# Four edits to a fused graph network kernel: a split last product, biases on four row groups, and two reorderings

## What was changed

- The last product (GCN3B) was made in two column halves of 512, each copied out and stored. It is now made in pieces of 512, 256 and 256 columns, in three banks, with three copies (VectorE, ScalarE, VectorE) and three stores.
- `b_parts` and `sel` get a fourth group of rows. Bias products of columns 0 to 511 use rows 0 to 43, those of columns 512 to 1023 rows 64 to 107, instead of rows 0 to 75 for both. This takes one more load of the biases, two more ScalarE copies and one more VectorE subtraction at the start.
- The row sums follow the whole of K2 instead of its sixth chunk, and VectorE adds K2's bias ahead of copying them out.
- ScalarE's casts of O's first two chunks stood ahead of the exponentials. One now follows the sixteen exponentials, the other the second copy of the transposed probabilities.

```diff
-SR, BR = 76, 76
+SR, BR, ROWS = 108, 76, 44
+LAST = FILL[GCN3A, 1]
+ENDS = ((FILL[GCN3B, 0], 0, HB), (FILL[GCN3B, 1], HB, HB + F), (LAST, HB + F, D))
@@ sync
-                    for p in (0, 32, 64):
+                    for p in (0, 32, 64, 96):
                         sp.dma_start(b_raw[p:p + 12, :], biases).then_inc(biases_loaded, 16)
...
-            for j in range(2):
-                sp.wait_ge((left_ready, right_ready)[j], 1)
-                sp.dma_start(out[:, hcols(j)], x[:, hcols(j)]).then_inc(stored, 16)
+            for e, (_, left, right) in enumerate(ENDS):
+                sp.wait_ge(end_ready[e], 1)
+                sp.dma_start(out[:, left:right], x[:, left:right]).then_inc(stored, 16)
@@ scalar
-            a.activation(sel[:, :, :], sel_f, ACT.Copy).then_inc(sel_ready, 1)
+            step(a.activation(sel[:, :, :], sel_f, ACT.Copy))
+            for p in (0, 32):
+                a.activation(sel[64 + p:64 + p + 12, :, :], sel_f[p:p + 12], ACT.Copy).then_inc(sel_ready, 1)
...
-            weights_hi(BEFORE[O] + 2)
             a.activation(early[:, :], eps[:, :], ACT.Exp)
             for p in range(4):
                 act.wait_ge(max_ready, p + 1)
                 for hh in range(4 * p, 4 * p + 4):
                     a.activation(S[:, hh, :], S[:, hh, :], ACT.Exp, bias=nmax[:, hh:hh + 1],
                                  accum_out=rsum[:, 0, hh:hh + 1]).then_inc(exp_ready, 1)
+                if p == 3:
+                    weights_hi(BEFORE[O] + 1)
             for p in range(4):
                 b = wait_full((f"probsT{p // 2}", p % 2))
                 a.activation(PT[:, 4 * p:4 * p + 4, :], tview(b, N), ACT.Copy).then_inc(drained[b], 1)
+                if p == 1:
+                    weights_hi(BEFORE[O] + 2)
...
-            b = wait_full((GCN3B, 1))
-            a.activation(x[:, hcols(1)], psum[b][0:N, :], ACT.Copy).then_inc(right_ready, 1)
+            (b, n), left, right = ENDS[1]
+            act.wait_ge(full[b], n)
+            a.activation(x[:, left:right], psum[b][0:N, 0:F], ACT.Copy).then_inc(end_ready[1], 1)
@@ vector
-            v.tensor_tensor(b_parts[32:44, :], b_raw[32:44, :], b_parts[32:44, :].bitcast(f32), ALU.subtract)\
-                .then_inc(bias_lo, 1)
+            for p in (32, 96):
+                v.tensor_tensor(b_parts[p:p + 12, :], b_raw[p:p + 12, :], b_parts[p:p + 12, :].bitcast(f32),
+                                ALU.subtract).then_inc(bias_lo, 1)
...
+            biased_out("k2T", K2, k2T)
             b = wait_full(("rowsum", 0))
             for p in (0, 32):
                 step(v.tensor_copy(rs[p:p + 12, :], psum[b][0:12, 0:N]))
...
-            biased_out("k2T", K2, k2T)
...
-            b = wait_full((GCN3B, 0))
-            v.tensor_copy(x[:, hcols(0)], psum[b][0:N, :]).then_inc(left_ready, 1)
+            for e in (0, 2):
+                (b, n), left, right = ENDS[e]
+                dve.wait_ge(full[b], n)
+                v.tensor_copy(x[:, left:right], psum[b][0:N, 0:right - left]).then_inc(end_ready[e], 1)
@@ tensor
-                        lhs, rows = sel[:, i, :], SR
-                    ins = t.matmul(psum[b][0:N, 0:cols], lhs, b_parts[0:rows, j * HB:j * HB + cols], start=opens,
+                        rows = slice(64 * j, 64 * j + ROWS)
+                        lhs = sel[rows, i, :]
+                    ins = t.matmul(psum[b][0:N, 0:cols], lhs, b_parts[rows, j * HB:j * HB + cols], start=opens,
...
-            whole(K2, "kT", kT, 4, 6)
+            whole(K2, "kT", kT, 4)
             pe.wait_ge(A23_ready, 1)
             b = refill(("rowsum", 0))
             t.matmul(psum[b][0:12, 0:N], bcol[:, :], A2T[:, :], start=True, stop=True).then_inc(full[b], 1)
-            whole(K2, "kT", kT, 6)
...
-            for j in range(2):
-                b = FILL[GCN3B, j][0]
+            for (b, _), left, right in ENDS:
...
-                        ins = t.matmul(psum[b][0:N, :], lhs[:, 2, k, :], rhs[:, r, hcols(j)], start=False,
-                                       stop=(k == 1 and n == 2))
+                        ins = t.matmul(psum[b][0:N, 0:right - left], lhs[:, 2, k, :], rhs[:, r, left:right],
+                                       start=False, stop=(k == 1 and n == 2))
                 ins.then_inc(full[b], 1)
```

More of the change, by code:

```diff
@@ L98, in gnn_kernel @@
         h = sb("h", [N, D])
-        ev = sb("ev", [N, 2, D])
+        ev_all = sb("ev", [P, 2, D])
+        ev = ev_all[0:N]
         a_hi = sb("a_hi", [P, 3, KC, N], f32r)
@@ L118, in gnn_kernel @@
         y = ev[0:N, 0, :]
-        b_parts = sb("b_parts", [BR, D], f32r)
-        b_raw = ev[0:BR, 1, :]
+        b_parts = sb("b_parts", [SR, D], f32r)
+        b_raw = ev_all[0:SR, 1, :]
         sel = sb("sel", [SR, 12, N], f32r)
@@ L199, in gnn_kernel @@
         pool_step, dve_step, act_step = sem("pool_step"), sem("dve_step"), sem("act_step")
-        left_ready, right_ready, stored = sem("left_ready"), sem("right_ready"), sem("stored")
+        end_ready = [sem(f"end_ready{e}") for e in range(3)]
+        stored = sem("stored")
         x_kept = sem("x_kept")
@@ L242, in _ @@
                     load(turn * RAW + r, r)
-            for j in range(2):
-                sp.wait_ge((left_ready, right_ready)[j], 1)
-                sp.dma_start(out[:, hcols(j)], x[:, hcols(j)]).then_inc(stored, 16)
-            sp.wait_ge(stored, 32)
+            for e, (_, left, right) in enumerate(ENDS):
+                sp.wait_ge(end_ready[e], 1)
+                sp.dma_start(out[:, left:right], x[:, left:right]).then_inc(stored, 16)
+            sp.wait_ge(stored, 48)
         @block.gpsimd
@@ L360, in _ @@
             act.wait_ge(sel_f_ready, 1)
-            a.activation(sel[:, :, :], sel_f, ACT.Copy).then_inc(sel_ready, 1)
-            act.wait_ge(biases_loaded, 48)
+            step(a.activation(sel[:, :, :], sel_f, ACT.Copy))
+            for p in (0, 32):
+                a.activation(sel[64 + p:64 + p + 12, :, :], sel_f[p:p + 12], ACT.Copy).then_inc(sel_ready, 1)
+            act.wait_ge(biases_loaded, 64)
             a.activation(b_parts[:, :], b_raw, ACT.Copy).then_inc(bias_hi, 1)
@@ L568, in _ @@
             v.tensor_copy(C[:, 0, :], psum[b][0:N, 0:N]).then_inc(drained[b], 1)
-            dve.wait_ge(act_step, 3)
+            dve.wait_ge(act_step, 4)
             v.scalar_tensor_tensor(ews[:, 3, :], ew, 0.0, ews[:, 2, :], ALU.max, ALU.add)
@@ L701, in bias @@
                             wait_drained(("rowsum", 0))
-                        lhs, rows = rs[:, :], BR
+                        lhs, rows = rs[:, :], slice(0, BR)
                     else:
-                        lhs, rows = sel[:, i, :], SR
-                    ins = t.matmul(psum[b][0:N, 0:cols], lhs, b_parts[0:rows, j * HB:j * HB + cols], start=opens,
+                        rows = slice(64 * j, 64 * j + ROWS)
+                        lhs = sel[rows, i, :]
+                    ins = t.matmul(psum[b][0:N, 0:cols], lhs, b_parts[rows, j * HB:j * HB + cols], start=opens,
                                    stop=False)
@@ L991, in _ @@
             t.matmul(psum[b][0:12, 0:N], bcol[:, :], A2T[:, :], start=True, stop=True).then_inc(full[b], 1)
-            whole(K2, "kT", kT, 6)
-            pe.wait_ge(sel_ready, 1)
-            pe.wait_ge(bias_lo, 1)
+            pe.wait_ge(sel_ready, 2)
+            pe.wait_ge(bias_lo, 2)
             bias(V2)
@@ L1058, in _ @@
             bias(GCN3A)
-            residual(GCN3B, 3, opens=True)
+            for e, ((b, n), left, right) in enumerate(ENDS):
+                pe.wait_ge(drained[b], n - 1)
+                pe.wait_ge(x_kept, 3 + min(e, 1))
+                t.matmul(psum[b][0:N, 0:right - left], ident[:, :], x[:, left:right], start=True, stop=False)
             pe.wait_ge(scaled, 3)
@@ L1074, in _ @@
             ins.then_inc(full[b], 1)
-            bias(GCN3B, opens=False)
+            for e, ((b, _), left, right) in enumerate(ENDS):
+                rows = slice(64 * min(e, 1), 64 * min(e, 1) + ROWS)
+                settle(t.matmul(psum[b][0:N, 0:right - left], sel[rows, GCN3B, :], b_parts[rows, left:right],
+                                start=False, stop=False))
             wait_drained((GCN3A, 0))
```

## What the kernel has to compute

```
# layer 0: attention over 16 heads of 64, with a mask from the edges
q, k, v    = h @ wq.T + bq, h @ wk.T + bk, h @ wv.T + bv
q2, k2, v2 = q @ wiq.T + biq, k @ wik.T + bik, v @ wiv.T + biv
attn = softmax(q2 k2 / 8 + mask)            # per head, 96 x 96
x = x + (attn v2) @ wo.T + bo
# layer 1: two mean-aggregating layers       x = x + sage(relu(sage(h)))
# layer 2: one normalized graph convolution  x = x + A2 (h @ W.T + b)
# layer 3: 1024 -> 256 -> 1024               x = x + A3 (relu(A3 (h @ W1) + b1) @ W2) + b2
```

## Baseline

| What | us |
|---|---|
| Median of three runs | 190.36 (190.32 to 191.83) |
| Profiled execution, its own time | 189.06 |
| Its span on the core | 187.3 |
| TensorE matmul busy | 175.6 (94%) |
| VectorE busy | 96.2 (51%) |
| ScalarE busy | 67.3 (36%) |
| The chain that ended last: TensorE, DMA, VectorE, ScalarE | 72%, 13%, 7%, 5% |

### Its profile

How to read it: one execution, slowest core, us unless ns; L and a number is a source line. 1 busy time by engine, 2 the same in 40 slices (tenths; PEclk the granted TensorE clock), 3 DMA queues, 4 the chain that set the end, 5 groups by cost and what they waited for, 6 DMA issues and landing times.

```text
span 187.3 us, 5560 instructions
## 1 busy us (share of the span) xinstructions
PE 175.6 (94%) x2474; PEld 136.0 (73%) x2474; DVE 96.2 (51%) x155; ACT 67.3 (36%) x113; POOL 8.6 (5%) x28
## 2 busy tenths in 40 slices
PE   7899989999999959987999999999999999999983
PEld 3687989999999847643566489999676773776661
DVE  5418500322407363437789640003899975995831
ACT  3524400000000030298487040004797763791511
POOL 7820000000000000000000000000000000000000
PEclk9999999999999999996999999999999999999999
DMA  4999999999989986767099904999999999200002
GB/s 142 351 351 356 422 416 425 416 401 408 394 327 313 371 269 215 310 273 290 14 387 332 385 5 161 394 397 383 353 366 416 418 425 422 89 3 0 0 0 84
DMA packets 8657, 53.79 MB, mean 287 GB/s; under 512 B 1142, under 2 KB 1174, under 8 KB 2876
## 3 DMA queue, kind: packets, MB, share of 16 engines
q1 hardware_dynamic: 8636, 53.46, 74.3%
HBM read 53.06 MB, written 0.39 MB: 285 GB/s over the span
## 4 chain that ended last, share of the span: by engine, by line
PE 72%; DMA 13%; DVE 7%; ACT 5%; issue 1%; SPq 1%; DVEq 0%; ACTq 0%
PE bank L816 34%; PE bank L741 24%; DMA raw<-in_weights 13%; PE bank L902 3%; PE bank L1071 2%; PE bank L1088 2%; PE bank L717 2%; PE bank L849 2%; ACT w_hi L323 1%; PE bank L1016 1%; PE bank L705 1%; ACT late L376 1%; DVE stats L464 1%; DVE stats L476 1%; DVE x L473 1%
## 5 line engine op out<-in xcount | busy, mean ns | idle before, releaser
L816 PE MATMUL bank<-turned,raw 128*64 128x96 f32 x1792 | 78.5, 247 | 0.9 <-DMA raw<-in_weights 0.5
L816 PEld LDWEIGHTS bank<-turned,raw 128*64 128x64 f32 x1792 | 74.9, 137 | 3.5 <-issue 1.2
L435 DVE TENSOR_TENSOR w_lo<-raw,w_hi 128x1024 fp32r<-128x1024 f32 x36 | 41.7, 1219 | 19.2 <-ACT w_hi L323 19.1
L323 ACT ACTIVATE w_hi<-raw 128x1024 fp32r<-128x1024 f32 x36 | 35.4, 1049 | 30.5 <-DMA raw<-in_weights 30.5
L741 PE MATMUL bank<-w_hi,a_hi 128*96 128x512 f32 x64 | 21.4, 401 | 0.0
L741 PE MATMUL bank<-w_lo,a_hi 128*96 128x512 f32 x64 | 20.9, 393 | 0.0
L741 PE MATMUL bank<-w_hi,a_lo 128*96 128x512 f32 x64 | 20.3, 393 | 0.0
L456 DVE TENSOR_TENSOR turned<-bank,packed_i 128x384 f32<-128x384 f32 x12 | 6.7, 557 | 24.0 <-PE bank L816 23.6
L370 ACT ACT_TABLE_LOAD x1 | 1.3, 1283 | 45.7 <-DVE deg L588 45.7
L741 PEld LDWEIGHTS bank<-w_hi,a_hi 128*96 128x96 f32 x64 | 9.9, 161 | 5.7 <-DVE w_lo L435 1.5
L741 PEld LDWEIGHTS bank<-w_hi,a_lo 128*96 128x96 f32 x64 | 10.3, 161 | 4.5
(11 more groups left out here) (163 smaller groups left out, 138.5 us busy)
## 6 DMA issues: line engine op xcount, KB each, us to landing
raw<-in_weights SPq DMA_DIRECT2D x45, 1024.0 KB, 7.1
raw<-in_weights SPq DMA_DIRECT2D x10, 512.0 KB, 9.4
x<-in_x SPq DMA_DIRECT2D x2, 192.0 KB, 2.6
out_x<-x SPq DMA_DIRECT2D x2, 192.0 KB, 2.1
ev<-in_biases SPq DMA_DIRECT2D x3, 48.0 KB
packed_i<-in_packed SPq DMA_DIRECT2D x1, 45.5 KB, 8.1
side_bias<-in_side SPq DMA_DIRECT2D x1, 32.0 KB, 9.0
late<-in_edge_rows SPq DMA_DIRECT2D x1, 13.0 KB
```

The costliest lines, as they stand in the source:

```text
L323: a.activation(w_hi[:, s % RING, :], raw[:, u % RAW, c, :], ACT.Copy).then_inc(hi_ready, 1)
L435: v.tensor_tensor(w_lo[:, s % RING, :], raw[:, u % RAW, c, :], w_hi[:, s % RING, :].bitcast(f32), ALU.subtract).then_inc(raw_used[u % RAW], 1)
L816: ins = t.matmul(psum[b][lo:lo + P // 2, n * N:(n + 1) * N], raw[:, u % RAW, c, col:col + P // 2], tile[:, k, :], start=False, stop=stop a ...
```

## Expected

TensorE was taken to bound the kernel nearly everywhere (94% busy), except twice around the softmax. Savings of 5.6 + 0.3 + 0.2 - 0.2 = 5.9 us from 190.36 gave 184.4 us, range 183.0 to 186.4.

## Measured

New time over old: 0.9673, so faster.

The changed kernel takes 183.97 us (median of four, 183.81 to 185.26) against 190.34 us before: a ratio of 0.9673, with a 95% interval of 0.9597 to 0.9749. That is faster by 3.3%, and 6.4 us by the medians. The profiled execution took 183.84 us with a span of 182.1 us, so 5.2 us less than the profiled execution before. Ratios leave out executions more than 1.5% above the fastest of their kernel, so they can differ from the quotient of the medians.

A forecast was written before the change was run, and what follows sets the result against it.

The forecast's parts named there:

- The wait ahead of the row sums: Before the row sums TensorE idles 2.11 us for A2T; K2's last two chunks fill it, later work about 2.4 us earlier.
- The exponentials behind O's load, casts and table: In the softmax, 3.4 us lost after the first maxima; exponentials would start with the maxima, at about 76.1 instead of 81.9.
- the last heads product 5.6 us earlier, at about 88.0 us: End of the heads: last product moves from 93.65 to about 88.0, 5.6 us earlier, from both softmax gains together.
- The rest shifts whole: After the last heads product: what follows is TensorE's chain and should move earlier as a whole.
- The end, 0.3 us: Kernel end: last copy of 256 columns takes 0.42 for 0.59 us, its store is half as large; about 0.3 us saved.
- A bias pair 0.2 us shorter ahead of SAGE1: Ahead of SAGE1: a bias pair on separate row groups may overlap, saving an estimated 0.2 of 0.63 us.
- The start, 0.2 us dearer: Kernel start: the extra load and copies cost at most about 0.2 us.
- The base: Whole kernel: 190.36 us before the change, from which the forecast subtracted 5.9 us.
- its sum of 5.9 us: Whole kernel: total saving, 5.6 at the heads + 0.3 end + 0.2 biases - 0.2 start.
- The danger that was named: Before the heads and O's product: casts and subtractions cost their 4.4 us in full, about 192.4 us; slower by over 1% 0.02.

## Afterwards

### Why the prediction was right, and where it was wrong

The measured 183.97 us lies 0.4 us from the 184.4 that was forecast. The main cause is the one that was forecast: two waits around the softmax, set by the order of the instructions alone, are gone. In the traces the stretch from the degrees to the bias of V2 shrank from 9.04 to 7.59 us, and that from there to the last product of the heads from 20.51 to 16.67. With the casts of O's weights put back ahead of the exponentials, and the rest of the change kept, the kernel took 188.5 us; with the row sums put back it took 187.2 us. By the traces the casts are the larger part, 4.05 us of the second stretch against 2.6 us of the first; by the times the two are not ranked, as their intervals overlap.

- **The wait ahead of the row sums.** Forecast: K2's last two chunks fill it, about 2.4 us. Held: the stretch from the degrees to the bias of V2 took 9.04 us with the row sums in the old place and 6.46 or 6.47 in three kernels with the new one. In a fourth it took 7.04 us, with a pause of TensorE of 0.45, and in the changed kernel's own trace 7.59, with pauses of 0.72 and 0.27: TensorE's next instructions had only just been loaded (see the last section).
- **The exponentials behind O's load, casts and table.** Forecast: they start with the first maxima, and the casts fill gaps behind them. They started 0.04 us after the maxima. The stretch shrank by 3.84 us between the two traces, where the forecast implied 3.2 (5.6 less 2.4). In the traces more than half of what the old place cost hung on the table load: with the load alone moved ahead of the casts, 2.58 of the 4.05 us came back (2.1 of 4.5 by the medians), 1.48 as the load and the small exponential. The rest went with TensorE getting its probabilities sooner and its clock staying at 1.00 instead of falling to 0.50; no run separates these two.
- **The step that failed: the last heads product 5.6 us earlier, at about 88.0 us.** It came at 89.13 us, 4.5 us earlier. The softmax was not to blame, as it gave 0.64 us more than was forecast; 0.77 us were lost before the degrees, and 0.99 us in the two pauses of TensorE, for which the forecast had no term.
- **The rest shifts whole.** Held: from the last heads product to the start of the last layer's second product it took 87.56 us before and 87.30 after.
- **The end, 0.3 us.** Undersized a little: 0.42 us between the traces, and 0.46 came back when the product was made in two halves again.
- **A bias pair 0.2 us shorter ahead of SAGE1.** A pair did shrink, from 0.63 to 0.41 us ahead of V2, but ahead of SAGE1 the product behind it then waited 0.24 us for its activations. With the biases on three row groups the kernel took 184.35 us, which is not told apart from 183.97.
- **The start, 0.2 us dearer.** Not settled. The degrees came at 64.10 and 64.60 us in two traces of the kernel before, at 65.44 with the biases undone, and at 64.87 to 66.60 in the five traces with the fourth load: the groups overlap. With the pauses of TensorE ahead of the degrees taken off (0 to 1.03 us), they come at 64.10, 64.32 and 64.56 without that load and at 64.80 to 65.57 with it. That points to a start dearer by more than 0.2 us; yet the kernel without that load was not shorter in all, 184.35 us.
- **The base.** The forecast took its sum of 5.9 us from the median of the kernel before, but rows of one trace gave the sum, and the traces differ by only 5.2 us. The medians differ by 6.4, and the kernel before can lose more than its first trace shows: in a second trace the clock fell to half behind the wait for A2T as well, and K2's last chunks took 1.65 us longer. Its executions scatter with the clock: none of the six later ones at 1.000 took over 189.62 us, and none of the twenty below it under 189.66. That this makes up the 1.2 us between 6.4 and 5.2 is not shown. A sum that was too large for the traces and a base that held a further loss offset each other.

The danger that was named, the casts standing on the path in full, came true in a small part: both casts and a subtraction are on the chain of the changed kernel, but the last heads product waited only 0.51 us for what stands behind them.

The granted clock of 0.50 is the lower of TensorE's two levels, 1.2 instead of 2.4 GHz. The Trainium skill (TensorE: Matmul & The Clock Gate, What's actually happening) says that the engine is throttled by default and that activity releases the clock; the traces agree as far as they go, with 1.00 where TensorE had been kept busy and 0.50 only behind its waits for A2T (2.35 us) and for the probabilities (0.90 to 1.41 and 1.19 us). Not every such wait was followed by 0.50: the one of 2.11 us for A2T was not.

The Trainium skill (ScalarE: Activation LUTs, What ACT_TABLE_LOAD costs) gives about 1283 ns for the load and about 1380 ns for a drain, 2.66 us in all. The load took 1.28 us here, but with the casts put back the cast ahead of it ended 0.02 us earlier and the small exponential behind it began 0.01 us later, so the switch cost 1.3 us; the measurement decides.

### What to carry to other kernels

In a kernel whose busiest engine is at 94%, look for the places where it waits and ask what the releasing engine did just before: here ScalarE idled for a load whose result nobody needed yet, while work that was needed stood behind it in program order. Put table loads where the engine idles, and casts for a later stage behind the work that the current stage waits for. Before subtracting rows of one trace from a median, see how far executions of the same kernel scatter, and whether the stretch that the change touches is what scatters.

### What the runs showed of the hardware that was not expected

- The same short wait of TensorE was cheap in one execution and dear in another. After 2.11 us of idle time in the first trace of the kernel before, K2's last chunks ran on at 2.79 us; after 2.35 us in the second, the granted clock fell to half and they took 4.44.
- Two bias products of 44 rows on separate row groups took 0.41 us on the chain where two of 76 rows on the same rows took 0.63.
- TensorE pauses in the middle of a row of like products, where the program waits for nothing. Behind the same 106 products of one stretch the chain shows an "issue" of 0.86 us with the row sums put back:

```profile
37.23 4.60 PE bank L830 x106
41.83 0.86 issue
42.69 3.79 PE bank L830 x86
```

It is 0.51 to 0.66 us in four other variants of the changed kernel, 0.07 in the changed kernel itself, 0.28 in the second trace of the kernel before and none in the first. The next place where pauses occur is 128 products on, and the two pauses of the changed kernel behind the degrees are 128 products apart. The 2483 products come with 19 packets of 16 KB, 0.31 MB in all, on a DMA queue that the profile names "instruction", so about 130 products to a packet. In the eight traces the product behind each of these pauses began 1.26 to 1.64 us after such a packet had landed. So TensorE had most likely run out of instructions, while the DMA engines were busy with weights; no run changes the instruction loads to test it.
